# Second products of keys and queries: from 32-bit matmuls to three 16-bit matmuls each

**Profile.** How to read it: one execution, slowest core, us unless ns; L and a number is a source line. 1 busy time by engine, 2 the same in 40 slices (tenths; PEclk the granted TensorE clock), 3 DMA queues, 4 the chain that set the end, 5 groups by cost and what they waited for, 6 DMA issues and landing times.

```text
span 1729.8 us, 39942 instructions
## 1 busy us (share of the span) xinstructions
PE 1617.3 (93%) x12429; PEld 1246.0 (72%) x12429; DVE 1098.5 (64%) x3414; ACT 931.8 (54%) x1408; POOL 1047.0 (61%) x1187
## 2 busy tenths in 40 slices
PE   5768989999999999999999999999999999999997
PEld 4546667776777777777877777777787787877554
DVE  5885575664864566666645746756555676554877
ACT  5434344435575765775666765766756756422110
POOL 3777776577764367747345553655474677554774
PEclk9889999999999999999999999999999999999999
DMA  6947989997866579757678676678567799999453
GB/s 210 338 149 197 259 236 251 247 275 206 216 186 157 149 173 244 190 150 208 142 170 197 156 186 165 170 172 200 151 182 200 179 260 222 242 244 241 145 161 116
DMA packets 502900, 343.39 MB, mean 199 GB/s; under 512 B 333593, under 2 KB 471985, under 8 KB 502705
## 3 DMA queue, kind: packets, MB, share of 16 engines
q1 hardware_dynamic: 456436, 214.92, 50.3%
q0 software_dynamic: 46080, 125.89, 26.0%
q10 hardware_dynamic: 188, 0.03, 0.0%
HBM read 96.37 MB, written 168.82 MB: 153 GB/s over the span
## 4 chain that ended last, share of the span: by engine, by line
PE 54%; POOL 15%; DVE 14%; issue 8%; ACT 3%; DMA 3%; SPq 2%; DVEq 0%; POOLq 0%; ACTq 0%
PE bank L1190 11%; POOL yg L1544 9%; PE bank L1033 7%; PE bank L1035 7%; PE bank L1034 7%; POOL xd L1530 5%; PE bank L1243 5%; PE bank L1194 3%; DVE xb L1823 2%; PE bank L1137 2%; PE bank L1138 2%; PE bank L1140 2%; PE bank L1304 2%; DVE h L1784 2%; DMA yg<-yd,idx 2%
## 5 line engine op out<-in xcount | busy, mean ns | idle before, releaser
L1530 POOL DMA_INDIRECT xd<-xs,idx x480 | 484.6, 1010 | 369.6 <-DVE idx L1681 154.6
L1544 POOL DMA_INDIRECT yg<-yd,idx x480 | 476.6, 993 | 193.0 <-issue 140.7
L1033 PE MATMUL bank<-xtp,gu 128*128 128x128 f16 (+1 forms) x1728 | 366.1, 238 | 10.3 <-DMA xtp<-xd 5.0
L1034 PE MATMUL bank<-xtp,gu 128*128 128x128 f16 (+1 forms) x1728 | 366.0, 238 | 0.0
L1035 PE MATMUL bank<-xtp,gu 128*128 128x128 f16 (+1 forms) x1728 | 365.4, 237 | 0.0
L1190 PE MATMUL bank<-dn,h 128*128 x1152 | 306.9, 390 | 10.4 <-DVE h L1784 5.4
L1784 DVE SCALAR_TENSOR_TENSOR h<-bank,h 128x512 f32<-128x512 f32 x240 | 165.6, 690 | 231.5 <-PE bank L1035 160.8
L1398 ACT ACTIVATE ybuf<-bank 128x512 f32<-128x512 f32 x288 | 171.3, 595 | 261.7 <-PE bank L1190 255.9
L1391 ACT ACTIVATE h<-bank 128x512 f32<-128x512 f32 x240 | 142.7, 597 | 301.1 <-PE bank L1140 169.7
L1190 PEld LDWEIGHTS bank<-dn,h 128*128 128x128 f32 x1152 | 204.5, 192 | 53.4 <-issue 24.0
L1823 DVE SCALAR_TENSOR_TENSOR xb<-yg,comb,xb 128x256 f32<-128x256 f32 x480 | 195.3, 479 | 54.3 <-DMA yg<-yd,idx 53.8
(11 more groups left out here) (252 smaller groups left out, 2850.7 us busy)
## 6 DMA issues: line engine op xcount, KB each, us to landing
yd<-ybuf SPq DMA_DIRECT2D x144, 256.0 KB
yd<-ybuf SPq DMA_DIRECT2D x288, 128.0 KB
xr<-xb SPq DMA_DIRECT2D x30, 512.0 KB
xb<-xr SPq DMA_DIRECT2D x30, 512.0 KB, 4.5
xb<-in_attn_x_dram SPq DMA_DIRECT2D x16, 512.0 KB, 5.6
out_dram<-xb SPq DMA_DIRECT2D x16, 512.0 KB
xd<-xs,idx POOLq DMA_INDIRECT x480
yg<-yd,idx POOLq DMA_INDIRECT x480
```

Of the source, the lines that this page charges most:

```text
L1033: pe.matmul(out_ap, a_hi, b_hi, start=(i == 0), stop=False)
L1034: pe.matmul(out_ap, a_hi, b_lo, start=False, stop=False)
L1530: pool.indirect_dma_start(out=xd[buffer_of[q]][:, :], out_offset=bass.IndirectOffsetOnAxis(ap=idx[:, r % SEQS, t, k:k + 1], axis=0), in_=x ...
L1544: pool.indirect_dma_start(out=yg[:, half, t % 2, j].bitcast(U32), out_offset=None, in_=yd[buffer_of[q]][:, :], in_offset=bass.IndirectOffs ...
```

**Starting point.**

| | before |
|---|---|
| time, median of three runs | 1732.29 us (1731.59 to 1733.59) |
| profiled execution, its time | 1731.78 us |
| profiled execution, its span | 1729.8 us |
| TensorE (PE) busy | 1617.3 us, 93% of the span |
| VectorE (DVE) busy | 1098.5 us, 64% |
| GpSimd (POOL) busy | 1047.0 us, 61% |
| ScalarE (ACT) busy | 931.8 us, 54% |
| second products (L1243) in the chain that ended last | 5% of the span |

**Computes.**

```python
q = _heads(softplus(gelu(x @ q_w1.T + q_b1) @ q_w2.T + q_b2), bsz, ntok)
k = _heads(softplus(gelu(x @ k_w1.T + k_b1) @ k_w2.T + k_b2), bsz, ntok)
v = _heads(gelu(x @ v_w.T + v_b), bsz, ntok)
...
x = x + 0.5 * ffn(layernorm(x))
x = x + attn(layernorm(x))
x = x + 0.5 * ffn(layernorm(x))
```

**Patch.** The weights of the second products are kept as a high and a low 16-bit part (`at2_hi`, `at2_lo`). `gelu` of keys and queries runs twice on the same projection: first with a 16-bit result, into a half of `kqx` that is free then (`hi_of`), then with a 32-bit result into `act32` as before. A new VectorE piece, `act_lo`, subtracts the 16-bit result from the 32-bit one and writes the 16-bit rest over the first half of the same place (`lo_of`). `second_` waits for it and adds three 16-bit matmuls for each product. The scheduler's table has new estimates for `second`, `gelu` and `act_lo`; the rank shifts are the same. The scheduler makes a new order from this.

```diff
-                turnA=1.04, proj=2.60, second=3.47, ...
+                turnA=1.04, proj=2.60, second=2.65, ...
-                 silu=0.50, yev=0.50, xta_hi=1.10, gelu=2.0, ...
+                 silu=0.50, yev=0.50, xta_hi=1.10, gelu=3.0, ...
-                 dense_weights=1.6, dense_sum=0.79, ...
+                 dense_weights=1.6, act_lo=1.21, dense_sum=0.79, ...
...
         for i in range(2):
-            piece("second", (n, i), ("gelu", (n, i)), *[("kv", n - 1)] * was, *[("second", (n, 0))] * i)
+            piece("act_lo", (n, i), ("gelu", (n, i)))
+            piece("second", (n, i), ("act_lo", (n, i)), *[("kv", n - 1)] * was, *[("second", (n, 0))] * i)
...
-        at2 = sb("at2", [P, 2, KT, D])
+        at2_hi = sb("at2_hi", [P, 2, KT, D], F16)
+        at2_lo = sb("at2_lo", [P, 2, KT, D], F16)
...
+        def hi_of(i):
+            return flat(kqx[:, 1, 2 * i:2 * i + 2]).bitcast(F16).rearrange("p (h c) -> p h c", h=2)
+
+        def lo_of(i, h):
+            return act32[:, i, h].bitcast(F16)[:, 0:TOK]
...
             def second_(key):
                 n, i = key
                 pe.wait_ge(gelu_done, 6 * n + 2 * i + 2)
-                if n == 0:
-                    pe.wait_ge(w_copied, nth("w_copy", len(groups) - 3 + i) + 1)
+                pe.wait_ge(act_lo_done, 4 * n + 2 * i + 2)
                 for t in range(TT):
...
-                    for k in range(KT):
-                        last = pe.matmul(dst, act32[:, i, k, t * P:(t + 1) * P], at2[:, (K2, Q2)[i], k],
-                                         start=(k == 0), stop=(k == KT - 1))
+                    c, a = slice(t * P, (t + 1) * P), (K2, Q2)[i]
+                    last = three(dst, [(hi_of(i)[:, k, c], lo_of(i, k)[:, c], at2_hi[:, a, k], at2_lo[:, a, k]) for k in range(KT)])
...
+                    if i < 2:
+                        act.activation(hi_of(i)[:, h], side("proj", key, h)[:], ACT.Gelu, scale=INV_W, bias=bias_col[:, i, h:h + 1])
                     act.activation(act32[:, i, h], side("proj", key, h)[:], ACT.Gelu, scale=INV_W,
                                    bias=bias_col[:, i, h:h + 1]).then_inc(gelu_done, 1)
...
+            def act_lo(key):
+                n, i = key
+                for h in range(2):
+                    dve.wait_ge(gelu_done, 6 * n + 2 * i + h + 1)
+                    dve.tensor_tensor(lo_of(i, h), act32[:, i, h], hi_of(i)[:, h], ALU.subtract).then_inc(act_lo_done, 1)
```

More of the change, by code:

```diff
@@ L139 @@
         PE=dict(turn_w=0.45, small=0.4, turnR=0.90, logits=0.62, rank=0.15, turn_tab=0.23, gate=1.31, up=1.31, down=0.87, dense_down=0.87,
-                turnA=1.04, proj=2.60, second=3.47, gproj=1.31, kv=1.79, z=0.45, apply=1.79, regroup=0.88, out=3.91),
+                turnA=1.04, proj=2.60, second=2.65, gproj=1.31, kv=1.79, z=0.45, apply=1.79, regroup=0.88, out=3.91),
         ACT=dict(small_hi=0.6, w_hi=0.50, w_copy=0.50, norm=1.98, normA=1.98, xs_hi=0.95, xtf_hi=0.91, xtf_lo=0.91, sigmoid=0.30,
-                 silu=0.50, yev=0.50, xta_hi=1.10, gelu=2.0, absolute=0.95, exp=1.95, ln=1.95, gate_gelu=1.9, ot=1.56),
+                 silu=0.50, yev=0.50, xta_hi=1.10, gelu=3.0, absolute=0.95, exp=1.95, ln=1.95, gate_gelu=1.9, ot=1.56),
         POOL=dict(rootR=1.7, rootA=1.7, scatter=5.1, gather=5.1),
@@ L146 @@
                  statsA=1.85, xta_lo=1.21, add_bias=1.21, gate_bias=0.61, finish=1.25,
-                 dense_weights=1.6, dense_sum=0.79, kv_mask=0.34, mix=3.03, gate_out=1.34, residual=1.32))
+                 dense_weights=1.6, act_lo=1.21, dense_sum=0.79, kv_mask=0.34, mix=3.03, gate_out=1.34, residual=1.32))
     MOVES = dict(wload=0.8, load=1.6, store=1.6, zero_rows=5.5, xload=3.4, ystore=0.85, scatter=1.87, gather=1.87)
@@ L159 @@
              "experts", "rank", "slots", "weights")
-    MIDDLE = ("gather", "combine", "statsA", "normA", "turnA", "xta_hi", "xta_lo", "proj", "gelu", "second", "add_bias",
+    MIDDLE = ("gather", "combine", "statsA", "normA", "turnA", "xta_hi", "xta_lo", "proj", "gelu", "act_lo", "second", "add_bias",
               "absolute", "exp", "ln", "finish", "kv", "kv_mask", "z", "mix", "apply", "gate_out", "regroup", "ot", "out",
@@ L206, in __init__ @@
         self.groups, self.n_ffn = weight_groups()
-        self.split, self.n_weights = [kind in ("gu", "at") for kind, _ in self.groups], len(self.groups)
+        self.split, self.n_weights = [kind in ("gu", "at", "at2") for kind, _ in self.groups], len(self.groups)
         self.lay_out()
@@ L774, in macaron @@
         gelu_done = sem("gelu_done")
+        act_lo_done = sem("act_lo_done")
         gproj_done = sem("gproj_done")
@@ L840, in resident @@
             if kind == "at2":
-                return [at2[:, i].rearrange("p k o -> p (k o)")]
+                return [t[:, i].rearrange("p k o -> p (k o)") for t in (at2_hi, at2_lo)]
             return [pw[:].rearrange("p j o -> p (j o)")]
@@ L1895, in _ @@
                            count_big=count_big, pick_big=pick_big, count_rest=count_rest, table_cols=table_cols, table=table, prod=prod, shared_sum=shared_sum, combine=combine,
-                           add_bias=add_bias, gate_bias=gate_bias, finish=finish_kq, kv_mask=kv_mask, mix=mix,
+                           act_lo=act_lo, add_bias=add_bias, gate_bias=gate_bias, finish=finish_kq, kv_mask=kv_mask, mix=mix,
                            gate_out=gate_out, residual=residual))
```

**After the run.** Change in run time: +1.2%.

The changed kernel takes 1754.73 us (1752.51 to 1757.85) against 1732.46 us for the kernel before in the same comparison: 1.0123 times as long, 95% interval 1.0108 to 1.0139. It was forecast faster, at 1715 us, and is 22 us slower.

The account below looks back on a forecast made before the run. It took TensorE as the bound through the attention blocks: 1732 us, less 27 for shorter second products, plus 10 for idle time, nothing for elementwise work, gives 1715 us; 8 times in 10 between 1700 and 1735.

Parts of the forecast that it names:

- A second product: Each second product on TensorE was to take 2.59 us, 0.86 us less for each of 32 groups: 27 us.
- 41 and 44 were forecast: Added elementwise work: 64 activations, about 41 us more on ScalarE; 64 subtractions, 44 us more on VectorE.
- time taken off TensorE here should come off the end nearly in full: From first key and query products to the attention blocks' end, TensorE is the bound, so its 27 us shorten the kernel.
- none of the elementwise work on the path: VectorE and ScalarE have room on average, so their added 44 and 41 us were to put nothing on the path.
- 10 us for more idle time on TensorE: Later second products and a new order under unchanged rank shifts were to add 10 us of TensorE idle time.
- The other side: New order idles TensorE another 2.5% of some 1,400 us: 35 us lost, about 1740 us; slower given 0.15.

**Why the prediction was wrong.**

- **Main cause.** The change makes the build-time scheduler write a new fixed order for every engine, and in that order TensorE loses more by waiting than its shorter matmuls save. In the profiled executions it is not busy for 145.3 us, before for 112.5. Of these 32.8 us, 24.2 are ahead of the down products of the routed experts, which wait for the product with silu on VectorE and for an eviction on ScalarE (10.4 us before, 34.6 us after; 23.1 us with the old work in the changed kernel's order). The order decides: the same new work with other rank shifts, the constants by which the scheduler ranks the pieces, ran at 0.9881 of the time before, 42 us faster than the changed kernel at 1.0123, with TensorE not busy for 114.1 us. Whether the new work pays depends on the order too. Of the 21.3 us lost, the changed kernel's order costs the old work 9.9 us as well (1.0057), and in it the new work is 11.4 us slower than the old; with the other rank shifts the new work is 8.5 us faster than the old (0.9881 against 0.9930, where the intervals just meet).
- **What was right.** A second product takes TensorE 2.62 us in place of 3.45 us, 26.6 us over 32 groups; the added gelu takes 44.1 us of ScalarE and the subtraction 42.5 us of VectorE, where 41 and 44 were forecast. The Trainium skill, "FP8 and Floating Point Precision", section "Matmul Precision", says that a true 32-bit product makes four passes through the array. The trace agrees: 2.62 us with three 16-bit matmuls for each product is close to three quarters of 3.45 us. The records show a 32-bit product as two matmuls of about 0.216 us each, twice the 0.109 us of a 16-bit one.
- **The step that failed first: "time taken off TensorE here should come off the end nearly in full".** It was read from a busy share of 97% to 98%. With the changed kernel's order held fixed, replacing the 32-bit products by 16-bit ones, without the second gelu and the subtraction, moved the time only from 1.0057 to 1.0031: 4.5 us of the 26.6, and from the ends of the intervals at most 12. In the profiled executions of these two runs TensorE's busy time fell by 21.5 us and its open time rose by 12.2: in this fixed order, part of what was taken off TensorE came back as waiting. The profile before had a sign that TensorE does not set the end alone: only 54% of the chain that ended last was on it.
- **The second: none of the elementwise work on the path.** Leaving out the second gelu and the subtraction in the changed kernel's own order brought the ratio from 1.0123 to 1.0031: 15.9 us, 10 to 22 from the ends of the intervals. The engines had room on average (ScalarE is busy 55% of the span), but VectorE and ScalarE also serve the expert tiles: TensorE's idle time ahead of the routed experts' down products was 29.7 us without this work and 34.6 us with it. How much of the 15.9 us is the added step and how much the load is not shown. With the wait of the second product for the subtraction taken away and the work kept, the ratio was 1.0076, with an interval from 1.0046 to 1.0107; the trace of the changed kernel shows no instruction that waited for the subtraction.
- **The third: 10 us for more idle time on TensorE.** It grew by 32.8 us. For the new order alone the size was right: the old work in the new order was 9.9 us slower than before (1.0057). As a spread it was far too small: changing the scheduler's estimate of the second product in the kernel before from 3.47 to 3.45, with no other edit, cost 34 us (1.0195), and a range of 1700 to 1735 us had no room for that.
- **The other side.** The prediction named this mechanism as the strongest way to a loss: another 35 us of idle time on TensorE as silu, the products behind it or the gathers come late, and 1740 us. The idle time came near that, 32.8 us more. The time came at 1754.73 us: the 1740 us still had 27 us of TensorE's time taken off, and its busy time fell by 9.5 us (1617.3 to 1607.8).
- **The sum as measured.** In the changed kernel's order: 9.9 us for the order, 4.5 us off for the products, 15.9 us for the elementwise work, 21.3 us together. It holds for this order; the old and the new work with the other rank shifts show that the shares are not properties of the change.

The pace of the attention sequences does not explain the outcome by itself. The normalisation of a sequence follows the last every 65.6 us before and every 68.4 us after; but with the other rank shifts the new work has 66.5 us, slower than before, and the kernel is 20.6 us faster than before.

Not settled: which pieces of an order make TensorE wait. With the other rank shifts the idle time ahead of the routed experts' down products is 23.0 us, so these waits are 11.6 of the 31.2 us of open time between the two orders of the new work. In the kernel before with the nudged estimate 24.2 of the 38.3 us by which its span is longer lie at the end: from the start of the last sequence's normalisation it takes 372.1 us in place of 347.9.

**What to carry to other kernels.**

In a kernel whose order comes from a scheduler with chosen ranks, a change is two changes, the work and the order. Measure them apart: new order with old work, and new work in more than one order, before the work is judged. Give the old work the better order too: here it gained 12.1 us by it, more than half of the 20.6 us of the new work in that order. When time is taken off the busiest engine, read its open time as well as its busy time, and what it waits for: here 26.6 us of shorter matmuls went with 32.8 us more open time.

**What was not expected of the hardware.**

Nothing in the chip itself: the durations of the changed pieces came near those forecast from before, and the granted clock of the profiled executions lay between 0.978 and 0.985. What was not expected is how far the same work spreads by order alone: 42 us between two orders of the new work (0.9881 and 1.0123) and 46 us between two orders of the old (0.9930 and 1.0195).
